# A wait for landed transfers ahead of every second tile of a mixture-of-experts dispatch, with the orders planned anew

## The chip, the cores and the metric

The kernel runs on one core of one Trainium2 chip. The metric is the device time of one execution in microseconds (us); lower is better. Everything is in 32 bits except for a few bf16 matmuls of ones and masks.

## The reference

Two layers, each `x = x + attention(norm(x)) * silu(ffn(norm(x)))`, on 16 sequences of 256 tokens with 128 features:

```python
def _L0_attn_ref(x, W, b):
    f = einsum('bsd,hd->bsh', x, W) + b
    e = einsum('bih,bjh->bij', f, f) + distance_bias(...)
    return einsum('bij,bjh->bih', softmax(e), f)

def _L0_ffn_ref(x, ...):
    shared = (silu(x @ shared_gate.T) * (x @ shared_up.T)) @ shared_down.T
    probs = sigmoid(x @ router_w.T + routing_bias)
    scores, indices = top_k(probs, 2)            # of 8 experts
    scores = scores / sum(scores)
    # w: each token's two scores at its two experts, 0 elsewhere
    g = silu(einsum('th,ehi->tei', xf, gate_w))
    u = einsum('th,ehi->tei', xf, up_w)
    return shared + einsum('tei,eih,te->th', g * u, down_w, w)

def _L1_attn_ref(x, Wqkv, temp, Wout, bout): ...  # token statistics per head: squares, softmax over heads
def _L1_ffn_ref(h, ...): ...     # per sequence one of 8 experts, chosen from its last token; gelu in its exact form

x = L0_attn_x
xn = _layernorm(x); x = x + _L0_attn_ref(xn, ...) * silu(_L0_ffn_ref(xn, ...))
xn = _layernorm(x); x = x + _L1_attn_ref(xn, ...) * silu(_L1_ffn_ref(xn, ...))
```

## The kernel before

The 4096 tokens are 32 tiles of 128, or 8 chunks `c` of 4 tiles, or 16 sequences `b` of 2 tiles. All tensors of the first layer stay in SBUF. The routed part goes through memory: each token is written twice, once for each of its two experts, into a list `xs_scratch` that is sorted by expert, and the list is worked off in 71 units `u` of 128 rows each, four units to a group `g` (18 groups).

The steps of the first layer, by the helper names in the code (each engine has helpers of the same names for its part of a step):

- `turn_in(c)`, `features(b)`, `gate(j)`, `up(j)`, `down(c)`: transposes, the features F, and the shared expert (TensorE L501, L514, L540, L546, L556).
- `best(g)`, `second(g)` on VectorE choose the two experts, for two groups of tiles: group 0 is tiles 0 to 11, group 1 tiles 12 to 31. `second` ends with the mask (L1241). `ranks(g)` on TensorE (L524, L525) counts, `positions(g)` on VectorE turns the counts into row numbers POS (L1280, semaphore `s_places`). `experts()` and `unit_rows` then make the table of units (`s_experts`), and `choose_w(u)` copies a unit's weights.
- `disp(t)` on GpSimd (L2488 to L2504): two indirect transfers (scatters) for tile t, one from XA for the first expert and one from XB for the second, 128 rows of 520 bytes each into `xs_scratch` at the rows POS. Each adds 16 to `d_disp[g]` when it has landed. disp(0) waits for group 0's positions, disp(12) for group 1's. Between them the 64 scatters wait for nothing.
- `fetch(u)` on SyncE (L277 to L290) brings unit u's rows back into one of 16 slots XS. fetch(0) waits for all of `d_disp[0]`; fetch(17) (`FULL`) waits for all of `d_disp[1]`; from unit 16 on each also waits for a slot and for the landing of an earlier result. `ends()` ahead of fetch(0) writes eight end rows (L353).
- `turn_x(g)` transposes four fetched units (TensorE L601, ScalarE to XG, L2048), `gate_up(u)` (L615), silu on ScalarE (L2057), `hidden(u)` on VectorE (L1377), `down_e(u)` (L623), and ScalarE's scaled copy of the result into YS (L2064), which has 8 slots: from unit 8 on it waits until the result of unit u - 8 has landed.
- `scat(u)` on GpSimd (L2519 to L2527) scatters a unit's result into `yc_scratch` and adds 16 to `d_y[u % 8]`; `collect(c)` on SyncE brings results back (L300) in three sets.
- Attention: `scores(b)`, `turn_s`, `turn_m`, `mix(b)` (L563 to L586). `fuse(j)` and `fuse_b` multiply the second layer's expert weights by its output matrix; `load_w2`, `store_w2`, `copy_w1`, `store_b` on SyncE move these weights.

The second layer (`turn1`, `proj`, `heads`, `spread`, `ff_up`, `ff_out`, `out1`, with `expert1(b)` loads on SyncE and `expand`, `add_bias` on GpSimd) starts for a chunk as soon as its results are collected.

The order of the work is written out by a planner: each engine's block ends in one long list of calls, some 400 on TensorE, and an engine does its calls strictly in that order. Semaphore waits inside the helpers make them correct in any timing; TensorE's and ScalarE's calls name a PSUM bank `k`, and TensorE's also the semaphore that says when that bank is free. So whatever an engine waits for holds all that stands behind it in its list. Behind the dispatch on GpSimd stand scat(0) to scat(70). On TensorE, gate_up(0) to (15) and down_e(0) to (14) stand ahead of turn_x(4), as do all of attention and `fuse`.

Of the kernel before, what the change touches and what calls it, by code (L numbers as in the profile page):

```python
# [26 lines left out]
CA = 3  # L27
# [28 lines left out]
class Tally:  # L56
# [5 lines left out]
    def up(self):  # L62
        self.n += 1
        return 1
# [6 lines left out]
def program(nc, D, out):  # L71
    with ExitStack() as ctx:
# [172 lines left out]
        def _(e):  # L245
# [108 lines left out]

            copy_w1()
# [6 lines left out]
            fetch(5)  # L362
            fetch(6)
# [4 lines left out]
            load_w2()  # L368
# [5 lines left out]
            store_b()  # L374
# [72 lines left out]
            expert1(5)  # L447
            expert1(6)
# [4 lines left out]
            store(0)  # L453
# [4 lines left out]
            expert1(15)  # L458
            store(1)
# [10 lines left out]
        def _(e):  # L470
# [278 lines left out]
            features(2, 4, s_sg, 1)  # L749
            features(3, 5, s_hh, 1)  # L750
            turn_in(2, 2)
            gate(2, 3)
            up(2, 0)
            features(4, 4, s_f, 3)
            down(0, 5, s_f, 4)
            features(5, 6, s_sg, 2)
            scores(0, 1)
            turn_in(3, 2)
            scores(1, 3, s_sg, 3)
            turn_in(4, 7)  # L760
            features(6, 0, s_hh, 3)
            features(7, 5, s_sh, 1)
            gate(3, 2)
            up(3, 4, s_f, 5)
            features(8, 6, s_f, 6)
            gate(4, 0, s_f, 7)
            up(4, 7)
            gate(5, 2, s_sg, 4)
            gate(6, 0, s_sg, 5)
            ranks(0, 2, s_sg, 6)  # L770
            down(1, 4)
            up(5, 7, s_hh, 5)
            up(6, 0, s_sg, 7)
            gate(7, 4, s_sh, 2)
            down(2, 2, s_places, 1)
            features(9, 7)
            turn_in(5, 0, s_hh, 7)
            up(7, 4, s_sg, 8)
            features(10, 5, s_f, 8)
            features(11, 6, s_f, 9)  # L780
            gate(8, 2, s_sh, 3)
            down(3, 7, s_f, 10)
            turn_in(6, 0)
            gate(9, 4)
            turn_in(7, 5, s_f, 11)
            features(12, 2, s_sg, 9)
            features(13, 7, s_sh, 4)
            gate(10, 6, s_f, 12)
            features(14, 0)
            features(15, 4, s_sg, 10)  # L790
            up(8, 5)
            up(9, 2, s_f, 13)
            gate(11, 7, s_f, 14)
            up(10, 6, s_sg, 11)
            gate(12, 0, s_f, 15)
            down(4, 4, s_f, 16)
            up(11, 5)
            up(12, 7, s_sg, 12)
            ranks(1, 2)
            gate(13, 6, s_hh, 11)  # L800
            down(5, 0, s_sg, 13)
            up(13, 4, s_sh, 5)
            gate(14, 5)
            up(14, 7, s_hh, 13)
            turn_f(1, 6, s_sg, 14)
            turn_f(2, 0, s_sh, 6)
            gate(15, 2, s_places, 2)
            fuse_b(5, s_sg, 15)
            turn_f(3, 6, s_ft, 2)
            turn_f(4, 0, s_ft, 3)  # L810
            unit_rows(2, s_sg, 16)
            turn_f(5, 6, s_ft, 4)
            down(6, 4)
            up(15, 0, s_ft, 5)
            turn_f(6, 7, s_hh, 15)
            turn_f(7, 2, s_experts, 1)
            down(7, 6, s_ft, 6)
            turn_s(0, 1)
            turn_s(1, 3)
            turn_m(0, 4, s_sh, 7)  # L820
            scores(2, 5, s_fb, 1)
            turn_m(1, 0)
            scores(3, 7, s_ft, 7)
            mix(0, 2, s_ft, 8)
            turn_s(2, 5)
            mix(1, 6, s_sh, 8)
            turn_s(3, 7)
            turn_m(2, 1)
            turn_x(0, 3)
            scores(4, 4, s_shift, 1)  # L830
            turn_m(3, 0, s_shift, 2)
            scores(5, 5)
            mix(2, 2, s_s, 1)
            turn_s(4, 4)
            mix(3, 7)
            turn_s(5, 5)
            turn_m(4, 6, s_s, 2)
            scores(6, 1, s_shift, 3)
            turn_m(5, 3, s_xg, 1)
            scores(7, 0, s_shift, 4)  # L840
            gate_up(0, 4)
            turn_s(6, 1)
            turn_x(1, 2, s_s, 3)
            mix(4, 5)
            turn_m(6, 7, s_s, 4)
            turn_s(7, 0)
            mix(5, 6, s_shift, 5)
            scores(8, 3, s_shift, 6)
            turn_m(7, 1)
            scores(9, 2, s_xg, 2)  # L850
            turn_s(8, 3)
            mix(6, 5, s_s, 5)
            turn_m(8, 7, s_shift, 7)
            mix(7, 0)
            turn_s(9, 2)
            scores(10, 6, s_s, 6)
            turn_x(2, 1, s_shift, 8)
            turn_m(9, 3)
            scores(11, 7, s_shift, 9)
            turn_s(10, 6)  # L860
            mix(8, 2)
            turn_m(10, 5, s_s, 7)
            mix(9, 0, s_s, 8)
            turn_s(11, 7)
            scores(12, 3, s_shift, 10)
            mix(10, 6)
            turn_s(12, 3)
            turn_m(11, 5, s_shift, 11)
            scores(13, 2, s_s, 9)
            turn_m(12, 7)  # L870
            scores(14, 0, s_s, 10)
            gate_up(1, 3)
            turn_s(13, 2)
            mix(11, 6, s_s, 11)
            turn_m(13, 5, s_shift, 12)
            turn_s(14, 0)
            mix(12, 7, s_shift, 13)
            scores(15, 2)
            turn_m(14, 6, s_s, 12)
            mix(13, 5, s_shift, 14)  # L880
            turn_s(15, 2)
            gate_up(2, 0)
            turn_m(15, 7, s_s, 13)
            mix(14, 6, s_shift, 15)
            fuse(0, 2)
            mix(15, 5, s_s, 14)
            fuse(1, 7, s_shift, 16)
            fuse(2, 6, s_s, 15)
            down_e(0, 4)
            down_e(1, 5, s_s, 16)  # L890
            fuse(3, 3)
            down_e(2, 2, s_fz, 1)
            gate_up(3, 0)
            gate_up(4, 4, s_ys, 1)
            turn_x(3, 7, s_fz, 2)
            gate_up(5, 5, s_ys, 2)
            down_e(3, 6, s_fz, 3)
            down_e(4, 3, s_fz, 4)
            gate_up(6, 2, s_ys, 3)
            gate_up(7, 1, s_xg, 3)  # L900
            gate_up(8, 0)
            down_e(5, 4)
            down_e(6, 6, s_ys, 4)
            gate_up(9, 5)
            gate_up(10, 3, s_ys, 5)
            down_e(7, 2)
            down_e(8, 7, s_xg, 4)
            gate_up(11, 1)
            down_e(9, 4, s_ys, 6)
            down_e(10, 6, s_ys, 7)  # L910
            gate_up(12, 0)
            down_e(11, 5)
            gate_up(13, 2, s_ys, 8)
# [1798 lines left out]
```

## Time and profile before

| | us |
|---|---|
| median of 3 runs (288.0 to 290.09) | 288.55 |
| the profiled execution | 289.0 |
| its span, first to last instruction | 287.2 |

The profile is of one execution. Times in its rows are microseconds from the span's start. PE is TensorE, DVE VectorE, ACT ScalarE, POOL GpSimd; SPq is SyncE's queue, which issues transfers. A row of a view in order of time gives start, duration, engine, line of the kernel, operation, what it writes and reads, how many were merged, and in brackets the idle time ahead of it with what ended it ("issue": nothing that the profile shows). The ends of matmuls are modelled, so neighbouring ones overlap in the rows, and the step from one start to the next is the better measure.

### The profile page before, as it was taken

How to read it: one execution, taken by the hardware profiler on the slowest of the kernel's cores; microseconds unless marked ns; L12 is line 12 of the kernel's file. 1: busy time of each engine (PE TensorE's matmuls, PEld its weight loads, DVE VectorE, ACT ScalarE, POOL GpSimd, SP SyncE). 2: the span in 40 equal slices, each digit the busy share in tenths (PEclk: the TensorE clock that was granted, in tenths of full speed). 3: DMA queues.
4: the chain of work that ended last, by engine and by line, in shares of the span. 5: the costliest groups of instructions: out<-in, count | busy, mean ns of one | idle time of the engine just before them, and what ended most of it. 6: DMA issues, size and time to landing. Idle time of an engine off the chain costs nothing.

```text
span 287.2 us, 6967 instructions
## 1 busy us (share of the span) xinstructions
PE 269.4 (94%) x1991; PEld 236.0 (82%) x1991; DVE 222.1 (77%) x830; ACT 203.7 (71%) x444; POOL 158.5 (55%) x175
## 2 busy tenths in 40 slices
PE   8999999999899999999999999999988789899793
PEld 5585675767799999999999999999974677799693
DVE  3899898998577753654565589996899799999975
ACT  2778386354665577545556566998699989999892
POOL 3100277777777777777766775666765062343310
PEclk9999999999999999999999999999999999999999
DMA  6997011134751116233433574333600642723534
GB/s 197 309 392 249 9 56 41 58 102 112 191 176 56 49 56 201 63 111 93 107 103 82 166 202 134 85 84 91 234 27 3 226 137 60 186 78 88 148 120 140
DMA packets 31397, 36.04 MB, mean 125 GB/s; under 512 B 4840, under 2 KB 24562, under 8 KB 31104
## 3 DMA queue, kind: packets, MB, share of 16 engines
q1 hardware_dynamic: 27040, 27.13, 32.5%
q0 software_dynamic: 4320, 8.47, 8.9%
q8 instruction: 17, 0.28, 0.4%
q14 instruction: 20, 0.16, 0.2%
HBM read 22.97 MB, written 14.12 MB: 129 GB/s over the span
## 4 chain that ended last, share of the span: by engine, by line
PE 53%; DVE 14%; ACT 11%; issue 9%; DMA 7%; SPq 2%; POOL 2%; DVEq 1%; ACTq 0%; POOLq 0%
PE PS L615 16%; PE PS L623 7%; PE PS L586 5%; PE PS L556 3%; PE PS L540 3%; DMA XB<-yc_scratch 3%; PE PS L546 2%; PE PS L514 2%; PE PS L474 2%; DMA yc_scratch<-YS,XS 2%; PE PS L601 2%; PE PS L563 2%; DMA WB<-wf_scratch 2%; PE PS L706 1%; PE PS L577 1%
## 5 line engine op out<-in xcount | busy, mean ns | idle before, releaser
L2526 POOL DMA_INDIRECT yc_scratch<-YS,XS x71 | 73.2, 1030 | 30.4 <-issue 15.2
L615 PE MATMUL PS<-XG,XT 128*128 128x128 f32 x568 | 70.9, 276 | 0.0
L615 PEld LDWEIGHTS PS<-XG,XT 128*128 128x128 f32 x568 | 67.0, 192 | 0.8 <-ACT XG L2048 0.2
L1389 DVE COPY XT<-WE 128x512 f32 x71 | 31.3, 449 | 30.8 <-PE PS L615 28.8
L2501 POOL DMA_INDIRECT xs_scratch<-XA,POS x32 | 31.4, 982 | 28.1 <-issue 27.8
L2057 ACT ACTIVATE EP<-PS 128x256 f32<-128x256 f32 x71 | 26.5, 385 | 27.0 <-PE PS L615 24.5
L623 PE MATMUL PS<-WE,HHE 128*128 x284 | 40.2, 278 | 1.6 <-DVE HHE L1377 1.4
L623 PEld LDWEIGHTS PS<-WE,HHE 128*128 128x128 f32 x284 | 35.5, 192 | 3.7 <-issue 3.7
L2501 POOL DMA_INDIRECT xs_scratch<-XB,POS x32 | 32.9, 1029 | 9.8 <-issue 9.4
L1377 DVE TENSOR_TENSOR HHE<-EP,PS 128x256 f32<-128x256 f32 x71 | 28.7, 414 | 3.3 <-ACT EP L2057 2.4
L2064 ACT ACTIVATE YS<-PS,XS 128x128 f32<-128x128 f32 x71 | 25.5, 373 | 2.6 <-PE PS L623 1.7
L2521 POOL TENSOR_TENSOR XA<-XA,EP 128x512 f32<-128x512 f32 x8 | 10.3, 1292 | 16.5 <-DMA EP<-bf_scratch 16.5
L1150 DVE TENSOR_SCALAR XA<-X,MV,RS 128x128 f32<-128x128 f32 x64 | 18.6, 359 | 0.6
L2512 POOL COPY XT<-C 128x256 f32<-128x256 f32 x16 | 7.2, 480 | 20.7 <-DVE C L1493 20.3
L586 PE MATMUL PS<-F,EP 128*128 128x129 f32 x128 | 17.2, 278 | 1.3 <-ACT EP L2033 1.3
L1139 DVE BATCH_NORM_STATS2 ST<-X 128x6 f32<-128x128 f32 x64 | 13.8, 276 | 4.6 <-DMA X<-in_x 4.6
L556 PEld LDWEIGHTS PS<-WB,EP 128*128 128x128 f32 x128 | 15.1, 192 | 2.6 <-DVE EP L1194 1.6
L586 PEld LDWEIGHTS PS<-F,EP 128*128 128x128 f32 x128 | 15.5, 191 | 1.8 <-ACT EP L2033 1.4
L540 PE MATMUL PS<-XT,WB 128*128 128x512 f32 x32 | 16.3, 596 | 0.5 <-ACT EP L2020 0.5
L556 PE MATMUL PS<-WB,EP 128*128 128x128 f32 x128 | 16.0, 278 | 0.0
L546 PE MATMUL PS<-XT,WB 128*128 128x512 f32 x32 | 15.9, 592 | 0.0
L2020 ACT ACTIVATE EP<-PS 128x512 f32<-128x512 f32 x16 | 9.4, 598 | 8.4 <-PE PS L540 8.2
(231 smaller groups left out, 585.2 us busy)
## 6 DMA issues: line engine op xcount, KB each, us to landing
XS<-xs_scratch SPq DMA_DIRECT2D x71, 65.0 KB
XB<-yc_scratch SPq DMA_DIRECT2D x8, 512.0 KB, 4.4
WE<-in_we SPq DMA_DIRECT2D x1, 3072.0 KB, 15.0
S<-wf_scratch SPq DMA_DIRECT2D x7, 257.0 KB, 2.7
X<-in_x SPq DMA_DIRECT2D x7, 256.0 KB, 4.7
out<-X SPq DMA_DIRECT2D x7, 256.0 KB, 2.9
XB<-wf_scratch SPq DMA_DIRECT2D x6, 257.0 KB, 3.7
yc_scratch<-YS,XS POOLq DMA_INDIRECT x71, 2.6
```

The costliest lines, as they stand in the source:

```text
L540: e.matmul(PS[k][:, :], WB[:, f * 128:(f + 1) * 128], tile(XT, 4 * c, 4), start=True, stop=True).then_inc(p_g, 1)
L546: e.matmul(PS[k][:, :], WB[:, 256 + f * 128:256 + (f + 1) * 128], tile(XT, 4 * c, 4), start=True, stop=True).then_inc(p_u, 1)
L556: m = e.matmul(PS[k][:, t * 128:(t + 1) * 128], HHS[:, (2 * c + f) % 3, t * 128:(t + 1) * 128], WB[:, 512 + f * 128:512 + (f + 1) * 128], ...
L586: m = e.matmul(PS[k][:, i * 129:(i + 1) * 129], PT[:, kb, j, i * 128:(i + 1) * 128], F[:, 2 * b + j, 0:129], start=j == 0, stop=j == 1)
L615: m = e.matmul(PS[k][:, f * 128:(f + 1) * 128], WC[:, u % 4, f * 128:(f + 1) * 128], XG[:, g % 2, j * 128:(j + 1) * 128], start=True, stop ...
L623: m = e.matmul(PS[k][:, 0:128], HHE[:, u % 3, f * 128:(f + 1) * 128], WE[:, bass.ds(reg[u // 4][u % 4] + (512 + f * 128), 128)], start=f = ...
L1377: e.tensor_tensor(HHE[:, u % 3, :], SGE[:, u % 3, :], PS[k][:, 256:512], ALU.mult).then_inc(s_hhe, 1)
L1389: e.tensor_copy(WC[:, u % 4, :], WE[:, bass.ds(reg[u // 4][u % 4], 512)]).then_inc(s_wc, 1)
L2057: e.activation(SGE[:, u % 3, :], PS[k][:, 0:256], ACT.Silu, bias=0.0, scale=1.0).then_inc(s_sge, 1)
L2064: e.activation(YS[:, u % 8, :], PS[k][:, 0:128], ACT.Copy, bias=0.0, scale=XS[:, g % 4, j, 129:130]).then_inc(s_ys, 1)
L2501: e.indirect_dma_start(out=xs, out_offset=bass.IndirectOffsetOnAxis(ap=POS[:, s, t:t + 1], axis=0), in_=T[:, t, :], in_offset=None, bounds ...
L2526: e.indirect_dma_start(out=yc, out_offset=bass.IndirectOffsetOnAxis(ap=XS[:, g % 4, j, 128:129].bitcast(U32), axis=0), in_=YS[:, u % 8, :] ...
```

## The change

On GpSimd each even tile of the dispatch, except for the first of a group, now waits until every transfer that its group has been given so far has landed (two transfers of 16 per tile):

```diff
             def disp(t):
                 g = 0 if t < 4 * CA else 1
                 if t == 0:
...
                 elif t == 4 * CA:
                     e.wait_ge(s_cols, 2)
                     e.wait_ge(s_places, 2)
                     e.wait_ge(s_xba, NC - CA)
+                elif t % 2 == 0:
+                    e.wait_ge(d_disp[g], 32 * (t - 4 * CA * g))
                 for s, T in ((0, XA), (1, XB)):
```

`4 * CA` is 12. And the lists of all five engines are written anew for it; no call is added or dropped. GpSimd's list:

```diff
             disp(27)
+            scat(0)
             disp(28)
             disp(29)
+            scat(1)
+            scat(2)
             disp(30)
             disp(31)
-            scat(0)
-            scat(1)
-            scat(2)
             scat(3)
...
+            add_bias(0)
             scat(66)
+            add_bias(1)
             scat(67)
```

SyncE's list:

```diff
+            store_b()
             copy_w1()
             ends()
             fetch(0)
...
             fetch(5)
+            load_w2()
             fetch(6)
...
             fetch(10)
-            load_w2()
...
             fetch(15)
-            store_b()
             store_w2(0)
...
             fetch(69)
-            fetch(70)
             collect(3)
             collect(4)
+            fetch(70)
             collect(5)
-            collect(6)
-            collect(7)
             expert1(0)
...
             expert1(5)
+            collect(6)
+            collect(7)
```

TensorE's list, up to the routing of group 0, the new side alone:

```
gate(2, 2); features(2, 3); features(3, 4, s_sg, 1); turn_in(2, 6, s_sg, 2); up(2, 5, s_hh, 1); features(4, 0)
features(5, 1, s_ft, 1); down(0, 2, s_sg, 3); turn_f(1, 3); turn_in(3, 6); scores(0, 4); scores(1, 7)
features(6, 0, s_f, 5); turn_f(2, 1); features(7, 5, s_hh, 3); gate(3, 2, s_sh, 1); ranks(0, 3, s_ft, 2)
```

Before, `down(0)` stood ahead of features(5), and gate(3), up(3), features(8), gate(4), up(4), gate(5) and gate(6) ahead of ranks(0). ranks(1) now stands behind gate(15) and turn_f(1) to turn_f(6); before, behind up(12) and gate(12). The four `fuse` calls move from the end of attention into its first half. Around the need for the dispatch, and ahead of the last units:

```
down_e(11, 6, s_ys, 9); down_e(12, 2); down_e(13, 0, s_ys, 10); down_e(14, 3); turn_x(4, 1, s_ys, 11)
down_e(15, 5); gate_up(16, 7); gate_up(17, 4); gate_up(18, 6, s_ys, 12); down_e(16, 2, s_ys, 13)
...
proj(2, 6, s_ys, 59) ... heads(0, 4, s_ys, 60) ... heads(1, 6, s_w, 3) ... heads(2, 5, s_ys, 61)
gate_up(70, 3, s_ys, 66); turn1(3, 4); down_e(68, 0); ff_up(0, 7, s_ys, 67); proj(3, 1, s_ys, 68); down_e(69, 4)
```

Before, proj(2), proj(3), turn1(3), the `heads` and ff_up(0) stood behind down_e(70). On VectorE choose_w(0) to choose_w(3) now stand together ahead of scores(0), and copy_b(3) ahead of positions(0); on ScalarE down_e(10), gate(13), gate(14), gate(15), down_e(11), down_e(12), down_e(13), turn_x(4) follow each other.

## Rows read from the trace of the kernel before

**Rows 1.** The page, part 1: busy us (share of the span) xinstructions of each engine.

```profile
PE 269.4 (94%) x1991; PEld 236.0 (82%) x1991; DVE 222.1 (77%) x830; ACT 203.7 (71%) x444; POOL 158.5 (55%) x175
```

**Rows 2.** Two stretches: length, busy us of each engine, granted clock, DMA share, GB/s.

```profile
69.00:215.00 146.00, 142.26 (x1207) 137.63 (x1206) 101.39 (x310) 98.46 (x236) 106.04 (x106) 1.00 0.40 116
215.00:287.20 72.20, 60.98 (x423) 52.13 (x421) 62.05 (x274) 64.31 (x145) 21.11 (x28) 0.99 0.40 118
```

**Rows 3.** GpSimd in order of time: start, us, line, operation [idle before <-what ended it].

```profile
33.28 1.15 POOL L2501 DMA_INDIRECT xs_scratch<-XA,POS  x1 [18.67 <-issue]
...
42.41 2.49 POOL L2501 DMA_INDIRECT xs_scratch<-XB,POS  x1 [0.30 <-issue]
...
64.47 1.00 POOL L2501 DMA_INDIRECT xs_scratch<-XB,POS  x1 [0.30 <-issue]
...
115.77 1.03 POOL L2501 DMA_INDIRECT xs_scratch<-XB,POS  x1 [0.30 <-issue]
...
180.28 0.97 POOL L2526 DMA_INDIRECT yc_scratch<-YS,XS  x1 [2.52 <-ACT YS L2064]
```

**Rows 4.** SyncE in order of time: the end stores, and the fetches from unit 0.

```profile
59.11 6.95 SPq L353 DMA_DIRECT2D xs_scratch<-YS  x8
68.72 6.76 SPq L290 DMA_DIRECT2D XS<-xs_scratch  x11
```

**Rows 5.** TensorE in order of time: turn_x(4).

```profile
127.89 0.60 PE L601 MATMUL PS<-C,XS 128*128 128x128 f32 x4
```

**Rows 6.** DMA issues by line: KB each, median us from issue to landing.

```profile
yc_scratch<-YS,XS POOLq DMA_INDIRECT x71, 2.6
...
XT<-in_w SPq DMA_DIRECT2D x1, 1024.0 KB, 5.8
```

**Rows 7.** The chain that ended last: two result scatters, from issue to landing.

```profile
196.52 2.12 DMA yc_scratch<-YS,XS
...
219.36 3.80 DMA yc_scratch<-YS,XS
```

**Rows 8.** ScalarE (L2064) and VectorE (L1280) in order of time: what GpSimd waited for.

```profile
108.06 0.41 ACT L2064 ACTIVATE YS<-PS,XS 128x128 f32<-128x128 f32 x1
...
179.14 0.37 ACT L2064 ACTIVATE YS<-PS,XS 128x128 f32<-128x128 f32 x1
...
32.09 0.18 DVE L1280 CAST POS<-RW 128x24 int32<-128x24 f32 x1
```

**Rows 9.** VectorE (the mask, L1241) and TensorE (ranks L524, gate, down, turn_in) in order of time.

```profile
26.95 0.26 DVE L1241 TENSOR_TENSOR BFC<-XS 128x96 bf16<-128x96 f32 x1
...
29.55 0.20 PE L524 MATMUL PS<-BFC 128*128 128x96 bf16 x1
...
33.20 1.02 PE L540 MATMUL PS<-XT,WB 128*128 128x512 f32 x2
34.06 1.95 PE L556 MATMUL PS<-WB,EP 128*128 128x128 f32 x16
35.85 0.63 PE L514 MATMUL PS<-WA,XT 128*128 128x137 f32 x4
36.32 0.60 PE L501 MATMUL PS<-C,XA 128*128 128x128 f32 x4
36.75 1.02 PE L546 MATMUL PS<-XT,WB 128*128 128x512 f32 x2
...
53.84 0.23 PE L524 MATMUL PS<-BFC 128*128 128x160 bf16 x1
```

**Rows 10.** SyncE in order of time: the issue of copy_w1.

```profile
11.28 0.66 SPq L323 DMA_DIRECT2D wf_scratch<-in_w  x1
```

**Rows 11.** TensorE's first matmuls: all 32, and the last five of them alone.

```profile
1.32 6.21 PE L474 MATMUL PS<-BFC 128*128 128x256 bf16 x32 [1.32 <-POOL ONE L2472]
...
6.82 0.71 PE L474 MATMUL PS<-BFC 128*128 128x256 bf16 x5
```

**Rows 12.** Who waited for whom: us in total, times, longest us; the longest of a matmul.

```profile
PE PS L706 <- DMA S<-wf_scratch: 1.6, 1, 1.6
```

More of the change, by code:

```diff
@@ L748, in _ @@
             turn_f(0, 1)
[L749 to L764, printed above, removed]
@@ L781, in _ @@
[L781 to L796, printed above, removed]
@@ L797, in _ @@
[L797 to L824, printed above, removed]
-            turn_s(2, 5)
[L826 to L829, printed above, removed]
@@ L830, in _ @@
-            scores(4, 4, s_shift, 1)
-            turn_m(3, 0, s_shift, 2)
+            gate(2, 2)
+            features(2, 3)
+            features(3, 4, s_sg, 1)
+            turn_in(2, 6, s_sg, 2)
+            up(2, 5, s_hh, 1)
+            features(4, 0)
+            features(5, 1, s_ft, 1)
+            down(0, 2, s_sg, 3)
+            turn_f(1, 3)
+            turn_in(3, 6)
+            scores(0, 4)
+            scores(1, 7)
+            features(6, 0, s_f, 5)
+            turn_f(2, 1)
+            features(7, 5, s_hh, 3)
@@ new lines, in _ @@
+            gate(3, 2, s_sh, 1)
+            ranks(0, 3, s_ft, 2)
+            up(3, 6)
+            gate(4, 1, s_ft, 3)
+            gate(5, 0, s_f, 7)
+            up(4, 2, s_sg, 4)
+            fuse_b(1, s_sg, 5)
+            gate(6, 3, s_places, 1)
+            gate(7, 0, s_sg, 6)
+            down(1, 6)
+            up(5, 2, s_hh, 5)
+            turn_in(4, 3, s_sg, 7)
+            up(6, 0, s_sg, 8)
+            features(8, 6, s_sh, 2)
+            gate(8, 3)
+            gate(9, 5, s_f, 8)
@@ new lines, in _ @@
+            down(2, 2)
+            up(7, 3, s_sg, 9)
+            features(9, 1, s_fb, 1)
+            turn_in(5, 0, s_hh, 7)
+            turn_in(6, 6, s_f, 9)
+            down(3, 5, s_sg, 10)
+            turn_f(3, 2, s_sh, 3)
+            features(10, 3)
+            features(11, 1, s_f, 10)
+            turn_in(7, 0)
+            features(12, 6)
+            up(8, 5, s_sh, 4)
+            gate(10, 2, s_ft, 4)
+            gate(11, 3, s_f, 11)
+            gate(12, 1, s_f, 12)
+            up(9, 0, s_xt, 7)
@@ new lines, in _ @@
+            turn_f(4, 6, s_f, 13)
+            features(13, 5, s_hh, 9)
+            features(14, 2, s_sg, 11)
+            down(4, 3, s_sg, 12)
+            features(15, 0)
+            up(10, 6, s_ft, 5)
+            up(11, 5, s_f, 14)
+            gate(13, 1, s_sg, 13)
+            up(12, 2, s_f, 15)
+            down(5, 3, s_sh, 5)
+            gate(14, 0, s_f, 16)
+            gate(15, 6)
+            turn_f(5, 5)
+            turn_f(6, 1, s_sg, 14)
+            ranks(1, 3, s_sh, 6)
+            up(13, 0, s_sg, 15)
@@ new lines, in _ @@
+            gate_up(68, 0, s_hhe, 66)
+            down_e(64, 1, s_ys, 62)
+            down_e(65, 3, s_ys, 63)
+            gate_up(69, 2, s_ys, 64)
+            down_e(66, 7)
+            down_e(67, 1, s_ys, 65)
+            gate_up(70, 3, s_ys, 66)
+            turn1(3, 4)
+            down_e(68, 0)
+            ff_up(0, 7, s_ys, 67)
+            proj(3, 1, s_ys, 68)
+            down_e(69, 4)
+            down_e(70, 0, s_ys, 69)
+            turn1(4, 2)
+            ff_up(1, 3)
+            heads(3, 6, s_ctr, 2)
@@ L2231, in _ @@
[L2231 to L2250 removed]
+            mix(15, 4)
@@ L2407, in _ @@
-            sel_exp(0)
-            turn1(5, 1)
-            squares(4, 7)
-            soft(0)
-            keep(4, 7)
-            choose1(1, 2)
-            squares(5, 5)
+            gate(42, 3)
+            turn_x(11, 5)
+            gate(43, 7)
+            down_e(39, 6)
+            down_e(40, 1)
+            gate(44, 2)
+            turn_x(12, 4)
+            gated(1)
+            down_e(41, 0)
+            gate(45, 5)
+            down_e(42, 6)
+            gate(46, 1)
+            down_e(43, 3)
@@ new lines, in _ @@
+            gate(54, 0)
+            down_e(52, 4)
+            turn1(0, 5)
+            gate(55, 6)
+            turn_x(14, 2)
+            turn1(1, 1)
+            down_e(53, 7)
+            down_e(54, 4)
+            turn_x(15, 3)
+            squares(0, 0)
+            keep(0, 0)
+            squares(1, 5)
+            down_e(55, 2)
+            keep(1, 5)
+            gate(56, 1)
+            gate(57, 7)
+            gate(58, 6)
+            gate(59, 4)
+            gate(60, 3)
+            down_e(56, 0)
@@ new lines, in _ @@
+            gate(61, 2)
+            gate(62, 5)
+            turn_x(16, 1)
+            down_e(57, 7)
+            gated(3)
+            down_e(58, 6)
+            turn1(2, 0)
+            down_e(59, 4)
+            gate(63, 7)
+            turn_x(17, 1)
+            gated(4)
+            squares(2, 6)
+            keep(2, 6)
+            gate(64, 2)
+            gated(5)
+            gate(65, 0)
+            choose1(0, 3)
+            down_e(60, 5)
+            soft(0)
+            sel_exp(0)
@@ new lines, in _ @@
+            soft(1)
+            soft(2)
+            down_e(69, 4)
+            down_e(70, 0)
+            squares(4, 5)
+            soft(3)
+            keep(4, 5)
+            turn1(5, 2)
+            ff_up(0, 7)
+            ff_up(1, 3)
+            squares(5, 2)
+            weigh_out(0)
+            choose1(1, 5)
+            ff_up(2, 1)
+            keep(5, 2)
+            soft(4)
+            weigh_out(1)
+            soft(5)
+            sel_exp(1)
+            ff_up(3, 0)
+            ff_up(4, 1)
```

1643 lines of the change are left out of this document (783 added, 860 removed).

## The prediction, made before any run of the changed kernel

> **What bounds the kernel now.** I read the busy shares first: TensorE works 94% of the span [rows 1]. Then two stretches: between 69 and 215 us TensorE is idle 3.7 of 146 us, behind 215 us 11.2 of 72, with the granted clock at 1.00 and 0.99 [rows 2]. So the expert units (L615, L623) run at the pace of the matmuls, and a delay matters only if it reaches a point at which TensorE, whose order is fixed, has nothing left that it may do. The third view is GpSimd's order of time, because the change puts its waits there. The dispatch is 64 scatters from 33.28 to 115.77 us, 1.275 us from start to start (0.97 and 0.30 idle; one takes 2.49 + 0.30, at 42.41, 1.5 more), and the scatters of results queue directly behind [rows 3]. The fourth is who needs the dispatch: SyncE's fetch of unit 17 waits for all of it, turn_x(4) on TensorE needs units 16 to 19, and it ran at 127.89 with no idle time of its own [rows 5]. How long a fetch takes to get there is summed below, 6.4 us from the last dispatch scatter's start; so the dispatch ended some 6 us ahead of need, and the change has to live on that.
>
> **The change part by part: the waits.** A wait stands ahead of tiles 2, 4, 6, 8, 10 and 14, 16, ..., 30: 5 + 9 = 14 (tiles 0 and 12 keep their old ones). Each asks for the full count, the scatter issued just before included, so it is never met on arrival unless a landing is shorter than an issue. Today the next scatter starts 1.275 us after that one; with the wait it starts after landing plus restart. Landing: a result scatter of the same form and nearly the same bytes (66 KB) landed 2.12 us from its start in a quiet place and 3.80 in a busy one, median 2.6 [rows 6, 7]. I take 2.4, between the quiet one and the median. Restart: GpSimd began a scatter 0.77 us after the ScalarE result it waited for (179.14 + 0.37 to 180.28), and its first dispatch 1.01 us after the positions (32.09 + 0.18 to 33.28) [rows 3, 8]. I take 0.8, the one in mid-stream. A wait then costs 2.4 + 0.8 - 1.275 = 1.9 us, and 14 x 1.9 = 26.6. Bounds: 2.1 without any restart gives 0.83, 11.6 in all. The nearest thing to the new wait, SyncE's fetch(0), was issued 68.72 - 64.47 = 4.25 us after the first group's last scatter started [rows 3, 4]: 2.97, and 41.6 in all. A gain on this queue is excluded, as a wait can't start its successor earlier and the shortest landing exceeds 1.275. I stay near 1.9 because fetch(0) had SyncE's own eight stores right ahead of it.
>
> The Trainium skill, page "DMA: Bandwidth & Descriptors", section "Anatomy of one DMA — SWDGE (gpsimd) path", puts a transfer at about 2.0 us plus its bytes over 436 GB/s, nearly all of it the wait for the write receipt; here that is an estimate of 2.15 us. Its "Rules for kernel authors" ask to wait late, so that this fixed part overlaps; this change waits at once, 14 times. By the page's figure the sum would be 3.5 us smaller; the trace's median lies above it.
>
> **Scatters moved into the dispatch.** scat(0) now stands ahead of tile 28, scat(1) and scat(2) ahead of tile 30. One of 1.275 us fits into a wait (3.2 us from start to start); two make 3 x 1.275 = 3.83, 0.65 over it. Their results exist by then: the first was written at 108.5 [rows 8].
>
> **The start of the dispatch.** The mask of group 0 was ready at 27.2, but ranks(0) ran at 29.55, behind gates and ups [rows 9]. Now only gate(3) and what precedes it stand ahead, so 2.3 us can go. features(5) now stands ahead of down(0), and a down takes 1.8 (34.06 to 35.85). Less 0.35 for a copy_b put ahead of the positions, the dispatch starts 3.8 us earlier, at 29.5 (0 to 6).
>
> **The second group's positions.** Ahead of ranks(1), now at 53.84 [rows 9], TensorE gets three gates (0.86 each), one down, six turn_f (0.43, as for a turn_in at 36.32) and fuse_b (0.3) more: 2.6 + 1.8 + 2.6 + 0.3 = 7.3 us, so 61, and the positions by 66. The first group's last scatter starts at 29.5 + 23 x 1.275 + 1.5 + 5 x 1.9 = 70, which hides it with 4 us to spare. The unit table comes some 7 us later too, and with it choose_w(0 to 3), which VectorE does ahead of scores(0): attention starts near 75 instead of 68. The dispatch being later still covers that, since what stands ahead of turn_x(4) is the same set of work in both orders.
>
> **What is queued behind the waits.** On GpSimd, scat(3) and all later ones. ScalarE's copy of unit 11 needs the YS slot of unit 3, so it waits for scat(3), and being in order it holds the silus behind it; TensorE has only units up to 15 to finish then. On SyncE, fetch(17) and all behind it.
>
> **SyncE's moves.** store_b goes to the front and waits for fuse_b, so copy_w1 behind it, issued at 11.28 today [rows 10], now runs some 30 us later, beside the dispatch. load_w2, equally 1 MB and 5.8 us to landing [rows 6], goes ahead of fetch(6). A scatter beside such traffic lands at 3.80 rather than 2.4; a megabyte meets at most one or two waits, so I add 1 us (0 to 2.8). The eight end stores and the fetches behind them come later than s_fb anyway. The late collects and stores that change places are issue slots of 0.4 to 0.6 us on a queue that waits: nothing.
>
> **The sum.** Last dispatch scatter: 115.77 - 3.8 + 26.6 + 0.65 + 1 = 140.2. Landed at 142.6; fetch(17), (18), (19) at 142.8, 143.4, 144.0 (0.61 apart, 6.76 for 11 [rows 4]); landed after the median 2.6, 146.6. turn_x(4): 146.6 - 127.9 = 18.7 us later. From there TensorE's work is the same, with no room to catch up before 215. Two terms more. **Clock:** after some 20 us with little work TensorE may come back at 1.2 GHz. At the kernel's start its matmuls came 0.20 us apart ((6.82 - 1.32) / 27), then 0.14 or less (0.71 / 5) [rows 11]: 5.5 us at half pace would lose 2.7. I take 2 (0 to 2.7). **Tail:** the new orders bring proj(2), proj(3), three heads, turn1(3) and ff_up(0) ahead of the last units, some 6 us of work; it can fill part of the 11.2 us idle. On GpSimd add_bias(0) and (1) now stand ahead of scat(66) and (67), and hold them if their bias rows come late: -1 for both (-4 to +4). The profiled execution is 289.0 (span 287.2 and 1.8 around it): 289.0 + 18.7 + 2 - 1 = 308.7. The runs' median lies 0.45 below the profiled one: 308.
>
> The Trainium skill, page "TensorE: Matmul & The Clock Gate", section "What's actually happening", calls the half clock the default that activity lifts. By that rule the 2 us are paid once behind the long stall; without it the sum is 306. The trace shows the start only, as no listed wait of a matmul exceeds 1.6 us [rows 12].
>
> **The rivals.**
> *The clock holds,* because the small pieces in the stall, down_e(11) to (14), keep it up: 306. For it: the clock stayed at 1.00 over every gap so far [rows 2, 12]. Against: gaps of 6 us and more were never there.
> *Landing is slow at every wait:* 2.97 each, last scatter at 154.2, turn_x(4) at 160.6: 289.0 + 32.7 + 2 - 1 - 0.4 = 322. For it: the 3.80 of rows 7. Against: that one had other transfers beside it.
> *The waits are hidden, or find their transfers landed:* turn_x(4) stays on time if the last dispatch scatter starts by 127.9 - 6.4 = 121.5; without waits it would be at 113.6, so 7.9 / 14 = 0.56 us per wait is free. Then 288. Against: landing without a restart already costs 0.83.
> *Faster:* at a price below 0.56 the new order alone decides, at one place, the idle time behind 215 us. If the work brought forward fills half of the 11.2 us, 289.0 - 5.6 - 0.4 = 283. For it: the gaps are there [rows 2]. Against: it needs the price that rows 7 and 8 exclude.
>
> **How the numbers follow.** Forecast 308: 0.58, its own range 300 to 315 (a price of 1.5 to 2.3, with tail and start). Clock holds, 306: 0.25. Slow landing, 322: 0.08. Hidden, 288: 0.05. Faster, 283: 0.04. A measurement of this kernel tells about 1% from no change (285.7 to 291.4): faster 0.04; same 0.06, the hidden case and a sliver of low prices; slower 0.90. The range 296 to 318 takes in prices of 1.1 to 2.5 and leaves out the hidden, faster and slow ends.
>
> **What would show it.** On GpSimd L2501: first scatter near 29.5, four at 1.275 and then a gap of some 2.2 us, 14 times over, last start near 140. SyncE: fetch(17) near 143. TensorE: idle some 18 us more between 107 and 147, turn_x(4) near 146.6, granted clock below 1.00 in a slice there. Wrong if turn_x(4) runs before 131, if the gaps are under 1 us, or if what lies behind turn_x(4), now 159 us, differs by more than 5.

## The result, and the profile after

The changed kernel takes 312.8 us (median of 10 runs, 310.91 to 317.16) against 288.46 (10 runs): 1.083 times as long, 95% interval 1.0788 to 1.0872. The forecast was 308, range 296 to 318. The ratios in this document compare runs in the faster of a kernel's two states alone, so they can differ a little from the quotient of two medians. The profiled execution took 314.38, 5.7 more than the 308.7 forecast for it.

The page of the changed kernel, busy time of each engine, answers to [rows 1]; under it the page's group of the dispatch scatters from XA, with their idle time and what ended it:

```profile
PE 279.6 (89%) x1991; PEld 243.9 (78%) x1991; DVE 225.4 (72%) x830; ACT 199.8 (64%) x440; POOL 159.2 (51%) x175
...
L2503 POOL DMA_INDIRECT xs_scratch<-XA,POS x32 | 32.1, 1004 | 54.4 <-DMA xs_scratch<-XB,POS 35.7
```

TensorE falls from 94% to 89%. Of the dispatch's idle time 35.7 us end at a landing, which happened nowhere in the dispatch of before.

GpSimd in order of time (as [rows 3]; disp is now L2503, scat L2528):

```profile
28.16 1.15 POOL L2503 DMA_INDIRECT xs_scratch<-XA,POS  x1 [12.66 <-issue]
...
50.40 0.97 POOL L2503 DMA_INDIRECT xs_scratch<-XA,POS  x1 [3.12 <-DMA xs_scratch<-XB,POS]
...
70.35 0.97 POOL L2503 DMA_INDIRECT xs_scratch<-XA,POS  x1 [0.30 <-issue]
...
88.97 0.97 POOL L2503 DMA_INDIRECT xs_scratch<-XA,POS  x1 [6.05 <-DMA xs_scratch<-XB,POS]
...
105.21 0.97 POOL L2503 DMA_INDIRECT xs_scratch<-XA,POS  x1 [4.24 <-DMA xs_scratch<-XB,POS]
...
113.79 0.97 POOL L2503 DMA_INDIRECT xs_scratch<-XA,POS  x1 [3.78 <-DMA xs_scratch<-XB,POS]
...
120.70 0.97 POOL L2503 DMA_INDIRECT xs_scratch<-XA,POS  x1 [2.11 <-DMA xs_scratch<-XB,POS]
...
132.72 1.18 POOL L2528 DMA_INDIRECT yc_scratch<-YS,XS  x1 [0.30 <-issue]
...
146.43 0.97 POOL L2503 DMA_INDIRECT xs_scratch<-XB,POS  x1 [0.30 <-issue]
147.70 0.97 POOL L2528 DMA_INDIRECT yc_scratch<-YS,XS  x1 [0.30 <-issue]
```

The rows are tiles 0, 6, 12, 16, 20, 22 and 24, scat(0), the last dispatch scatter and scat(3). Twelve waits show as idle time; those of tiles 28 and 30 are filled by scatters of results. Less the 0.30 between any two scatters, 35.7 - 3.6 = 32.1 us, 2.7 for each of the twelve. Five cost 1.8 (2.10 to 2.12 in the row), seven cost 2.0 to 5.75. From first start to last start the dispatch takes 118.27 us instead of 82.49 [rows 3].

SyncE in order of time (as [rows 4, 10]):

```profile
41.11 0.66 SPq L323 DMA_DIRECT2D wf_scratch<-in_w  x1
...
82.07 0.36 SPq L328 DMA_DIRECT2D XT<-in_w  x1
82.63 5.95 SPq L290 DMA_DIRECT2D XS<-xs_scratch  x10
...
97.44 2.91 SPq L332 DMA_DIRECT2D wf_scratch<-XT  x4
```

Put beside the rows of GpSimd: the wait of tile 6 (46.3 to 50.4) meets the copy of 1 MB issued at 41.11, which took 7.2 us to land, tile 16's (82.0 to 89.0) meets load_w2 and ten fetches, and tile 20's (100.0 to 105.2) stands right behind store_w2. Tile 22's, 3.78, has no transfer that SyncE issued beside it.

The chain that ended last, cut to where waits end and to its way to turn_x(4) (start, us, what; as [rows 7]):

```profile
81.95 6.24 DMA xs_scratch<-XB,POS
...
109.04 3.96 DMA xs_scratch<-XB,POS
...
117.62 2.29 DMA xs_scratch<-XB,POS
...
147.70 2.25 DMA yc_scratch<-YS,XS
150.16 2.05 DMA XS<-xs_scratch
152.25 1.11 PE PS L601 x4
```

A scatter lands 2.29 us from its start in a quiet place; the next starts at 120.70, so 0.79 is the restart. On the chain seven such waits can be read in this way, and the restart is 0.78 or 0.79 in each. The way to turn_x(4) doesn't go through the last dispatch scatter (146.43) but through scat(3): its landing, a fetch of 2.05, turn_x(4).

TensorE in order of time (ranks(1), the start of attention, turn_x(4) and what follows; as [rows 5, 9]):

```profile
65.64 0.23 PE L524 MATMUL PS<-BFC 128*128 128x160 bf16 x1
...
79.92 0.82 PE L569 MATMUL PS<-C,EP 128*128 128x128 f32 x2 [1.15 <-DVE RW L1354]
...
152.25 1.11 PE L601 MATMUL PS<-C,XS 128*128 128x128 f32 x4 [5.46 <-DMA XS<-xs_scratch]
...
154.05 5.07 PE L615 MATMUL PS<-XG,XT 128*128 128x128 f32 x24
```

And stretches of it (columns as in [rows 2]):

```profile
128.00:147.00 19.00, 17.33 (x149) 16.58 (x147) 9.85 (x24) 8.33 (x23) 14.41 (x15) 1.00 0.17 55
147.00:152.25 5.25, 0.00 (x0) 0.00 (x0) 0.00 (x0) 0.73 (x2) 4.03 (x5) 0.62 0.32 88
152.25:158.60 6.35, 6.35 (x29) 6.22 (x30) 1.39 (x4) 2.31 (x6) 4.83 (x6) 0.50 0.38 105
158.60:240.00 81.40, 81.04 (x700) 78.78 (x699) 61.63 (x187) 60.06 (x150) 53.51 (x52) 1.00 0.41 119
```

turn_x(4) runs 24.4 us later than before [rows 5], and from there to the end it is 312.6 - 152.25 = 160.35 us, against 159.3: all of the loss but 1 us lies ahead of turn_x(4). But only 5.46 us ahead of it are idle time on the dispatch. TensorE, with its own list, came to this point at 146.8, itself 18.9 later than before: attention started at 79.92 instead of some 69. So two late things stand side by side, TensorE's own work and the dispatch, and the experiments must say what each is worth.

### The profile page after: what moved, and what is told of

The parts are those of the page before. It is cut to its first block, busy times and chain, and to the rows that moved or that the text cites. A ratio compares the mean times of both kernels' runs of the same rounds, so it can differ in the third digit from the quotient of the medians.

```text
span 312.6 us, 6952 instructions
## 1 busy us (share of the span) xinstructions
PE 279.6 (89%) x1991; PEld 243.9 (78%) x1991; DVE 225.4 (72%) x830; ACT 199.8 (64%) x440; POOL 159.2 (51%) x175
## 4 chain that ended last, share of the span: by engine, by line
PE 46%; DVE 13%; issue 12%; DMA 11%; POOL 9%; ACT 8%; SPq 0%; POOLq 0%; DVEq 0%; ACTq 0%
PE PS L615 14%; DMA xs_scratch<-XB,POS 9%; POOL xs_scratch L2503 7%; PE PS L623 7%; PE PS L540 3%; PE PS L717 3%; PE PS L556 2%; PE PS L514 2%; PE PS L546 2%; DVE X L1558 2%; PE PS L601 2%; PE PS L706 2%; PE PS L474 2%; ACT L1982 1%; DVE XA L1150 1%
## 5 line engine op out<-in xcount | busy, mean ns | idle before, releaser
L2528 POOL DMA_INDIRECT yc_scratch<-YS,XS x71 | 73.7, 1038 | 33.4 <-ACT YS L2064 18.0
L615 PE MATMUL PS<-XG,XT 128*128 128x128 f32 x568 | 73.0, 281 | 0.4 <-issue 0.4
L615 PEld LDWEIGHTS PS<-XG,XT 128*128 128x128 f32 x568 | 69.0, 197 | 1.3 <-issue 1.1
L2503 POOL DMA_INDIRECT xs_scratch<-XA,POS x32 | 32.1, 1004 | 54.4 <-DMA xs_scratch<-XB,POS 35.7
L1389 DVE COPY XT<-WE 128x512 f32 x71 | 30.7, 443 | 35.7 <-PE PS L615 33.5
L2503 POOL DMA_INDIRECT xs_scratch<-XB,POS x32 | 31.5, 986 | 9.8 <-issue 9.8
L2064 ACT ACTIVATE YS<-PS,XS 128x128 f32<-128x128 f32 x71 | 25.4, 371 | 12.4 <-DMA yc_scratch<-YS,XS 6.8
L556 PEld LDWEIGHTS PS<-WB,EP 128*128 128x128 f32 x128 | 16.7, 208 | 5.3 <-DVE EP L1194 3.8
L540 PE MATMUL PS<-XT,WB 128*128 128x512 f32 x32 | 16.8, 632 | 3.9 <-DVE F L1177 2.9
L556 PE MATMUL PS<-WB,EP 128*128 128x128 f32 x128 | 17.3, 293 | 2.3 <-DVE EP L1194 2.3
L2514 POOL COPY XT<-C 128x256 f32<-128x256 f32 x16 | 8.1, 538 | 18.3 <-DVE C L1493 16.7
L546 PE MATMUL PS<-XT,WB 128*128 128x512 f32 x32 | 16.3, 596 | 0.0
L601 PE MATMUL PS<-C,XS 128*128 128x128 f32 x71 | 11.3, 282 | 5.6 <-DMA XS<-xs_scratch 5.6
```

The lines of the kernel that those rows point to most:

```text
L540: e.matmul(PS[k][:, :], WB[:, f * 128:(f + 1) * 128], tile(XT, 4 * c, 4), start=True, stop=True).then_inc(p_g, 1)
L546: e.matmul(PS[k][:, :], WB[:, 256 + f * 128:256 + (f + 1) * 128], tile(XT, 4 * c, 4), start=True, stop=True).then_inc(p_u, 1)
L556: m = e.matmul(PS[k][:, t * 128:(t + 1) * 128], HHS[:, (2 * c + f) % 3, t * 128:(t + 1) * 128], WB[:, 512 + f * 128:512 + (f + 1) * 128], ...
L615: m = e.matmul(PS[k][:, f * 128:(f + 1) * 128], WC[:, u % 4, f * 128:(f + 1) * 128], XG[:, g % 2, j * 128:(j + 1) * 128], start=True, stop ...
L1389: e.tensor_copy(WC[:, u % 4, :], WE[:, bass.ds(reg[u // 4][u % 4], 512)]).then_inc(s_wc, 1)
L2064: e.activation(YS[:, u % 8, :], PS[k][:, 0:128], ACT.Copy, bias=0.0, scale=XS[:, g % 4, j, 129:130]).then_inc(s_ys, 1)
```

## The experiments

Ratios are to the kernel before, with 95% intervals.

**e1 and e2: the two halves of the change.** e1 keeps the new orders and drops the waits; e2 keeps the old orders and adds them.

```diff
-                elif t % 2 == 0:
-                    e.wait_ge(d_disp[g], 32 * (t - 4 * CA * g))
```

> The changed kernel's orders on all five engines, without the waits. Theory A (the prediction's: the waits on the dispatch chain set the time and the orders alone are worth next to nothing): 286 to 292 us, turn_x(4) on TensorE at 124 to 131. Rival B (the new orders are late by themselves: the second group's positions come at 69 instead of 58, attention starts 11 us later, and scat(0), now ahead of tile 28, waits for the first result, which in these orders comes only behind all of attention, at 127): the dispatch from tile 28 on stands at 128 and its last scatter starts near 140, turn_x(4) at 144 to 147, time 304 to 308.

> The orders of before, with the 14 waits put in. Theory A (1.9 to 2.4 us per wait, and some 6 us of slack by way of the fetch, as the prediction has it): the last dispatch scatter at 142 to 149, turn_x(4) 21 to 27 us later than in the kernel before, 309 to 315 us. Rival B (the orders cost most of it and the waits little): under 303. Rival C (the dispatch is also held against the YS slots: YS of unit 8 came only 1.24 us behind the landing of scat(0), so the slack is 1.2 us and not 6): 315 to 320.

e1 took 308.8 us, 1.0761 (1.0654 to 1.0869); e2 321.85, 1.1176 (1.1062 to 1.1289). The time of e2 lies above every range that was expected, theory C's 315 to 320 included. The orders alone cost some 20 us and the waits alone some 33; together they cost 24. So theory A falls for the orders. And the changed kernel is 9 us faster than the old orders with the same waits. GpSimd and TensorE of e1:

```profile
71.67 0.97 POOL L2501 DMA_INDIRECT xs_scratch<-XA,POS  x1 [13.15 <-issue]
...
130.16 0.97 POOL L2526 DMA_INDIRECT yc_scratch<-YS,XS  x1 [17.80 <-ACT YS L2064]
```

```profile
148.84 0.66 PE L601 MATMUL PS<-C,XS 128*128 128x128 f32 x4 [2.18 <-DMA XS<-xs_scratch]
```

Without waits GpSimd sits idle 13 us for the second group's positions and 18 more in scat(0) for its first result, with the dispatch's last tiles queued behind. In e2 ScalarE and TensorE show what the late dispatch does:

```profile
150.82 0.37 ACT L2064 ACTIVATE YS<-PS,XS 128x128 f32<-128x128 f32 x1 [23.47 <-DMA yc_scratch<-YS,XS]
```

```profile
152.05 1.22 PE L623 MATMUL PS<-WE,HHE 128*128 x4 [21.98 <-DVE HHE L1377]
```

The first is the copy of unit 8's result into YS; it waits for scat(0), which stands behind the dispatch at 148.50 (117.10 before). TensorE stops for 22 us in a down_e, some 7 us ahead of turn_x(4) (158.71), as the silus stand behind that copy.

**e3: how much slack the dispatch had.** Old orders, the five waits of group 0 alone.

```diff
+                elif t % 2 == 0 and g == 0:
+                    e.wait_ge(d_disp[g], 32 * t)
```

> The orders of before, with the five waits of the first group only (tiles 2, 4, 6, 8, 10). All theories: the whole dispatch 9 to 11 us later. Theory A (6 us of slack): 3 to 5 us are left, 291.5 to 294 us. Rival C (1.2 us of slack, by way of scat(0) and the YS slots): 8 to 10 us are left, 296.5 to 298.5 us. Rival B (waits cost little): 288 to 290.

296.64 us, 1.0331 (1.0244 to 1.0418): theory C. SyncE of before and of e3, from fetch(16) on, and TensorE of e3:

```profile
120.10 3.73 SPq L290 DMA_DIRECT2D XS<-xs_scratch  x4
```

```profile
129.67 3.66 SPq L290 DMA_DIRECT2D XS<-xs_scratch  x4
```

```profile
136.43 0.66 PE L601 MATMUL PS<-C,XS 128*128 128x128 f32 x4 [1.31 <-DMA XS<-xs_scratch]
```

And the chain that ended last in e3, on its way to turn_x(4):

```profile
130.54 2.26 DMA yc_scratch<-YS,XS
...
132.99 3.39 DMA XS<-xs_scratch
...
136.43 0.67 PE PS L601 x4
```

The dispatch is 9.6 us late (scat(0) at 126.71 for 117.10), fetch(16) too, turn_x(4) 8.5: about 1 us was free, not 6. The chain shows why: the fetch that turn_x(4) waited for was issued when scat(3), started at 130.54, had landed.

**e4: is it the wait or the landing?** Old orders, waits for the pair of tiles before the last one, on two semaphores in turn.

```diff
+                p = (t - 4 * CA * g) // 2
+                if t % 2 == 0 and p >= 2:
+                    e.wait_ge(d_disp[g][p % 2], 64 * (p // 2))
```

> The orders of before, with 12 waits ahead of even tiles, each for the pair of tiles before the last pair (two semaphores taken in turn), so that its transfers were started 6.4 us earlier and have landed. Theory A (the price is landing plus restart; a wait that is met on arrival costs nothing): the steps on GpSimd stay at 1.275 us, 287.5 to 289.5 us. Rival D (each wait instruction costs GpSimd a restart of 0.8 us of its own, met or not): 12 x 0.8 = 9.6 us on the dispatch, 291.5 to 297 us.

288.94 us, 1.0009 (0.9959 to 1.0059). The page's group of the XA scatters of e4, and the one row of its dispatch with more than 0.31 us of idle time, the first scatter aside:

```profile
L2506 POOL DMA_INDIRECT xs_scratch<-XA,POS x32 | 31.8, 994 | 29.7 <-issue 27.5 <-DMA xs_scratch<-XB,POS 1.9 <-ACT YS L2066 0.3
```

```profile
83.30 0.98 POOL L2506 DMA_INDIRECT xs_scratch<-XA,POS  x1 [1.90 <-DMA xs_scratch<-XB,POS]
```

Eleven of the twelve waits are met on arrival and leave nothing but the 0.30 that lie between any two scatters anyway. The twelfth, that of tile 18, is not: it waits for tiles 14 and 15, whose last scatter started at 75.32, just before load_w2 (75.34) and five fetches. Less the restart of 0.79 it landed after some 7.2 us (an estimate), and the wait cost 1.6. Against the changed kernel's 32.1 us that is little, and the time doesn't show it. So the price is the landing and the restart, not the instruction; and one step of lag covered the landing everywhere but beside load_w2.

**e5 and e11: the three scatters of results.** Both put scat(0) to scat(2) back behind disp(31); e5 without the waits, e11 with them.

```diff
             disp(27)
-            scat(0)
             disp(28)
             disp(29)
-            scat(1)
-            scat(2)
             disp(30)
             disp(31)
+            scat(0)
+            scat(1)
+            scat(2)
             scat(3)
```

> The changed kernel's orders without the waits, and with scat(0), scat(1) and scat(2) put back behind the last dispatch. In the orders-alone kernel TensorE came to turn_x(4) at 148.84 and had sat idle for only 2.18 us ahead of it. Theory B1 (what is late in the new orders is TensorE's own path, which lost idle time and half-clock time in the routing and in attention): turn_x(4) still at 144 to 148, 303 to 309 us. Rival B2 (it is scat(0), which waits for the first result at 130 and holds the last eight dispatch scatters): the dispatch ends near 122 without it, turn_x(4) near 130 to 135, 288 to 296 us.

> The changed kernel, waits and all, with scat(0), scat(1) and scat(2) put back behind tile 31. Theory C (scat(3) is what fetch(19) and the YS slots wait for; a scatter ahead of tile 28 fills a wait and the two ahead of tile 30 fill another): the last dispatch scatter 0 to 1.3 us earlier than in the changed kernel, scat(3) 2.5 to 4 us later, turn_x(4) 2.5 to 4 us later, 315 to 317 us. Rival A (the last dispatch scatter counts): 311 to 313 us.

e5: 304.08 us, 1.0509 (1.0444 to 1.0573). TensorE of e5, turn_x(4) and four stretches between the routing and the end of attention:

```profile
146.37 0.60 PE L601 MATMUL PS<-C,XS 128*128 128x128 f32 x4
```

```profile
29.00:54.00 25.00, 21.36 (x108) 15.41 (x107) 15.04 (x61) 12.15 (x21) 18.91 (x21) 0.86 0.36 96
...
69.00:80.00 11.00, 7.08 (x36) 4.70 (x35) 9.93 (x50) 1.39 (x3) 6.64 (x7) 0.84 0.30 86
80.00:100.00 20.00, 17.82 (x124) 16.21 (x125) 12.20 (x41) 8.19 (x17) 15.13 (x17) 0.91 0.58 159
100.00:128.00 28.00, 24.97 (x188) 22.27 (x187) 17.72 (x64) 17.76 (x43) 17.28 (x18) 1.00 0.28 82
```

The dispatch ended at 121.48 here and held nothing up; turn_x(4) had no idle time of its own, and still ran at 146.37. So 18.5 of the 24.4 us are TensorE's own path in the new orders. In these stretches it is idle for 3.6 + 3.9 + 2.2 + 3.0 = 12.8 us, and by an estimate up to 7.1 (25 x 0.14 + 11 x 0.16 + 20 x 0.09) went to a lower clock; the kernel before was idle for 2.5 us between 29 and 128, at a clock of 1.00. Together that explains up to 17.4 of the 18.5. The largest of the gaps end at VectorE (3.0 us at F, L1177, 2.6 at RW, L1354, 2.3 at EP, L1194). Which edit of the lists makes them wasn't tried.

e11: 316.76 us, 1.0993 (1.0916 to 1.1071), about 4 more than the changed kernel. GpSimd and TensorE of e11:

```profile
149.76 0.97 POOL L2528 DMA_INDIRECT yc_scratch<-YS,XS  x1 [0.30 <-issue]
```

```profile
148.87 2.07 PE L623 MATMUL PS<-WE,HHE 128*128 x8 [5.41 <-ACT YS L2064]
```

scat(3) is 2.1 us later (2.5 to 4 were expected) although the dispatch ends at 144.66, 1.8 earlier (1.6 of that from tile 22's wait, 2.19 for 3.78); the YS slots stop TensorE as in e2. The time is that of theory C.

**e6: the same three scatters ahead, in the old orders with the waits.** The diff above read the other way, on e2.

> The orders of before with the 14 waits, and scat(0) put ahead of tile 28, scat(1) and scat(2) ahead of tile 30, as in the changed kernel. Theory C (fetch(16) to fetch(19) wait for the landing of scat(0) to scat(3), and the YS slots for the same; so it is the end of scat(3) that counts, and three scatters that fill waits shorten the way to it): last dispatch scatter 1 to 2 us later than in the waits-alone kernel, scat(3) 2 to 3 us earlier, YS of unit 8 no longer idle for 23 us; 317 to 320 us against 322. Rival A (the fetch path behind the last dispatch scatter counts): 322 to 324 us.

319.05 us, 1.1064 (1.0984 to 1.1144), 2.8 below e2. scat(3) starts at 150.24 instead of 152.33 although the dispatch ends later, 148.96 for 147.23. This fits theory C, but the intervals of the times overlap, so alone it shows nothing.

**e7: twice the waits.** `else:` for `elif t % 2 == 0:`, old orders.

> The orders of before, with a wait ahead of every tile but the first of each group: 30 waits for 14. Theory A (each wait stops the queue for landing plus restart, 1.8 us in a quiet place and up to 4.6 beside SyncE's traffic): 16 more at 1.8 to 2.4 us, 29 to 38 us more than the waits-alone kernel: 350 to 360 us. Rival E (two waits close together share a stall, or only every second transfer pair is slow): under 340 us.

351.16 us, 1.212 (1.2026 to 1.2214): 29.3 more than e2 for 16 more waits, 1.83 each. The price is paid per wait.

**e8: SyncE's traffic moved out of the way.** copy_w1 goes first again, and all four store_w2 go behind fetch(19); load_w2 stays.

```diff
-            store_b()
             copy_w1()
+            store_b()
...
             fetch(15)
-            store_w2(0)
...
             fetch(19)
+            store_w2(0)
```

> The changed kernel with two of SyncE's weight transfers moved out of the dispatch: copy_w1 (1 MB) first in SyncE's list as before the change, the four store_w2 behind fetch(19). Theory F (the dear waits, those of tiles 6 and 20, are dear because a scatter lands late beside such transfers): their idle time falls from 3.12 and 4.24 us to 2.1 to 2.4, the last dispatch scatter and turn_x(4) come 2.5 to 3.5 us earlier, 308.5 to 311 us. Rival G (the spread of the waits is the scatters' own): no change, 311.5 to 314 us.

311.4 us, 1.0768 (1.071 to 1.0825). GpSimd (tiles 6, 14 and 20) and TensorE of e8:

```profile
49.00 0.98 POOL L2503 DMA_INDIRECT xs_scratch<-XA,POS  x1 [2.20 <-DMA xs_scratch<-XB,POS]
...
79.85 0.97 POOL L2503 DMA_INDIRECT xs_scratch<-XA,POS  x1 [3.77 <-DMA xs_scratch<-XB,POS]
...
104.18 0.97 POOL L2503 DMA_INDIRECT xs_scratch<-XA,POS  x1 [2.11 <-DMA xs_scratch<-XB,POS]
```

```profile
149.61 0.66 PE L601 MATMUL PS<-C,XS 128*128 128x128 f32 x4 [3.61 <-DMA XS<-xs_scratch]
```

Both dear waits became cheap, from 3.12 to 2.20 and 4.24 to 2.11, as theory F says. Tile 14's rose to 3.77 in turn, and tile 16's, beside load_w2, was still 5.19. The dear wait also goes where store_w2 goes: in the old orders of e2 the stores are issued at 115.39, and there tile 24's wait is the dear one (4.92) and tile 20's is not (2.25). turn_x(4) came 2.6 us earlier; the time, 1.4 us less, lies just outside the 308.5 to 311 of theory F, and its interval overlaps that of the changed kernel.

**e9: the stall filled.** 36 matmuls of ones ahead of turn_x(4)'s wait; their result is overwritten.

```diff
+                if g == 4:
+                    when(free, n)
+                    for _ in range(36):
+                        e.matmul(PS[k][:, 0:256], BFC[:, 1, 0:128], BFC[:, 1, :], start=True, stop=True)
                 e.wait_ge(d_xs[g % 4], 64 * (g // 4) + 16 * nu[g])
```

> The changed kernel with 36 matmuls of ones (bf16, 256 columns, into turn_x(4)'s own bank, overwritten by it) ahead of turn_x(4)'s wait for its units. They compute nothing that is used. Theory H (the 5.5 us of idle time drop the clock, which was granted 0.50 from 152 to near 158.6 us, so 6.6 us of matmuls at half pace lose 3.3): the granted clock stays at 1.00 behind turn_x(4), 2.5 to 3.5 us less, 309 to 310.5 us. Rival I (TensorE is held there by other engines anyway, or the clock falls all the same): 312 to 314 us.

312.94 us, 1.0816 (1.0751 to 1.088): no difference. TensorE and its stretch behind turn_x(4) in e9:

```profile
147.45 4.09 PE L601 MATMUL PS<-BFC 128*128 128x256 bf16 x36
153.11 0.66 PE L605 MATMUL PS<-C,XS 128*128 128x128 f32 x4 [1.56 <-DMA XS<-xs_scratch]
...
154.45 2.94 PE L619 MATMUL PS<-XG,XT 128*128 128x128 f32 x24 [0.24 <-ACT XG L2052]
```

```profile
154.00:156.00 2.00, 1.76 (x15) 1.57 (x15) 0.00 (x0) 1.06 (x3) 1.58 (x2) 1.00 0.48 119
```

The clock stayed at 1.00, and 24 matmuls took 2.94 us for 5.07. Up to turn_x(5), 2.35 us are won (5.70 behind turn_x(4), 8.05 in the changed kernel), but turn_x(16) follows turn_x(4) after 72.3 us in one and 72.5 in the other. Some of the gain went at turn_x(11), which in e9 waited 0.42 for its units and in the changed kernel for nothing; the rest wasn't followed. Theory H was right on the clock and wrong on the time. The clock's loss shows where it happens, and by turn_x(16) it has been made up; how is open.

**e10: the new orders without the first group's waits.** `elif t % 2 == 0 and g == 1:`.

> The changed kernel with the waits of the second group only (tiles 14 to 30): the five of the first group are gone. In the old orders those five cost 9.5 us. Theory J (in the new orders the second group's positions come at 69.4 us, and tile 12 waits for them; the first group's waits end within 1 us of that and cost nothing): tile 12 starts at 69.5 to 71.7, no change, 311.5 to 314.5 us. Rival A (each wait costs its 1.8 to 2.8 us wherever it stands): 11 us less on the dispatch, of which 6 count before TensorE's own path to turn_x(4) binds at 146.4, 304 to 307 us.

311.62 us, 1.078 (1.0708 to 1.0851): theory J. GpSimd of e10, tile 12:

```profile
71.45 0.97 POOL L2503 DMA_INDIRECT xs_scratch<-XA,POS  x1 [11.81 <-issue]
```

The same five waits that cost 7 us (by the medians) to 9.5 us (by the ratio) in e3 cost nothing that shows here: tile 12 waits for the positions, which came at 70.60, whatever the first group does.

## Why the forecast held, and where its steps did not

**Price of a quiet wait: right.** Landing 2.4 + restart 0.8 - 1.275 = 1.9 was forecast; 2.29 + 0.79 - 1.275 = 1.8 was measured, in five of the twelve visible waits. e4 and e7 show that it is the landing, paid per wait. The Trainium skill, "DMA: Bandwidth & Descriptors", section "Rules for kernel authors", asks to wait late, so that the fixed part of a transfer overlaps. e4 agrees: one pair later, eleven of twelve waits were free.

**Price of a wait beside traffic: mis-sized.** The sum gave 1 us for traffic. The twelve visible waits came to 32.1, 9.3 over 12 x 1.9, 3.9 of it at tile 16 alone. e8 shows SyncE's transfers as the cause for tiles 6 and 20. For tile 16 load_w2 is the likely cause, but no run moved it alone. Tile 22's has no such neighbour and stays open: it was 3.78 in e9 and 3.55 in e10, and 2.19 in e11 with the same transfers. Less 1.3 us for an earlier start (28.16 for 29.5) and 0.7 in small terms, this term brought the last dispatch scatter to 146.43 instead of 140.2 and turn_x(4) to 152.25 instead of 146.6. These 5.7 us are the whole miss of the profiled execution (314.38 for 308.7).

**The way from the dispatch to turn_x(4): wrong, and right in its number by luck.** The forecast had fetch(17) wait for the last dispatch scatter, 6.4 us to turn_x(4), and read some 6 us of slack. e3 shows about 1: fetch(16) to (19) also wait for the landings of scat(0) to scat(3), which stood behind the whole dispatch. The measured distance was 5.8 us, as the new lists put three of the four scatters into the dispatch. Old orders would have paid 33 us (e2).

**The moved scatters: right on the queue, on a premise that failed.** +0.65 was forecast, three steps of 3.83 us in all around tile 30, and 3.84 was measured (138.54 to 142.38). But the results were to exist by then, as the first had been written at 108.5. The first result now comes at 127. With the waits scat(0), at 132.72, finds it; without them it holds the dispatch 17.8 us (e1). And the forecast had no term for what the move is worth on the way by scat(3), some 4 us by e11.

**The first group's waits: counted, but not on the path.** The forecast had the positions hidden behind the first group "with 4 us to spare". They were at hand at 69.4, and tile 12 started at 70.35 with the five waits and at 71.45 without them (e10). Two late things tied: without the five waits, the late positions would have held tile 12 just as long. That the sum took the 5 x 1.9 us from the waits, and nothing from the positions, came out right by luck.

**"The dispatch being later still covers that": true by 5.46 us only.** Forecast for attention was 75, measured 79.92; ranks(1) 65.64 instead of 61. But the sentence took TensorE to be on time up to turn_x(4). e5 shows it 18.5 us late by itself. So the sign "idle some 18 us more between 107 and 147" missed: TensorE was idle 4.4 us there, for 0.8 before, as it had lost its time since 29 us and had little left to stall. The 24 us are two paths side by side: TensorE's alone costs some 15 us of time (e5), and the dispatch, later still, adds some 9, of which 5.9 lie ahead of turn_x(4).

**The rival "faster", 283: its premise is wrong.** Without any waits the new orders win no time by the gaps behind 215 us; they lose 15 to 20 us (e5, e1).

**Clock and tail: right in their sum.** +2 and -1 were forecast, +1.05 was measured behind turn_x(4), with the clock at 0.50 for 6.35 us. The two were not measured apart, and this stretch differs by as much from run to run: with the old orders it took 159.3 us before, 157.9 in e4 and 157.1 in e3. The Trainium skill ("TensorE: Matmul & The Clock Gate", "What's actually happening") calls the half clock the default that activity lifts. e9 agrees, with 1.00 behind a filled stall.

## What to carry to other kernels

A wait for a transfer just given costs its landing and a restart each time, less the step that was paid anyway; one step later, eleven of twelve such waits were free here. Before the slack of a queue is read, follow every semaphore of the step that needs it, here the fetches' second one: the slack is what the last of them leaves. And orders that were planned around a wait can't be judged apart from it: measure each half alone, as their costs (20 and 33) need not add up to the whole (24).

## What the runs showed of the hardware

GpSimd's restart after a landing was 0.78 or 0.79 us in all seven waits that the chain shows, in quiet places and busy ones. Landing was not the same: 2.29 us in quiet places, 4.43 right behind four stores of 256 KB, 6.24 beside load_w2 and ten fetches, 3.96 once with no transfer of SyncE's issued beside it. TensorE idle for 5.46 us came back at 0.50 of its clock and ran so for 6.35 us.
